# Attention and mixture of experts: the layer norm of input 2 moves into the selection of phase 1

**Profile.** How to read it: one execution, slowest core, us unless ns; L and a number is a source line. 1 busy time by engine, 2 the same in 40 slices (tenths; PEclk the granted TensorE clock), 3 DMA queues, 4 the chain that set the end, 5 groups by cost and what they waited for, 6 DMA issues and landing times. The chain is left out here.

```text
span 1822.8 us, 40059 instructions
## 1 busy us (share of the span) xinstructions
PE 1769.0 (97%) x13200; PEld 1086.1 (60%) x13200; DVE 1381.7 (76%) x2986; ACT 992.6 (54%) x2010; POOL 370.0 (20%) x612
## 2 busy tenths in 40 slices
PE   7998999999999999999999999999999999999998
PEld 3444555555555555546645444878888887884443
DVE  5888887968778787788857555777777777777996
ACT  5535766246661566618844334666666666663332
POOL 0000000000000000001100771332323232224750
PEclk9999999999999999999999999999999999999999
DMA  9941433133331333316628885788888888867983
GB/s 365 398 155 36 109 60 60 44 88 67 58 65 43 85 63 68 79 65 116 113 79 195 300 290 189 261 297 301 287 294 288 299 287 290 305 213 261 303 277 117
DMA packets 277259, 331.34 MB, mean 182 GB/s; under 512 B 194216, under 2 KB 195752, under 8 KB 270000
## 3 DMA queue, kind: packets, MB, share of 16 engines
q1 hardware_dynamic: 253104, 189.66, 36.8%
q0 software_dynamic: 24064, 140.52, 21.5%
HBM read 216.87 MB, written 67.13 MB: 156 GB/s over the span
## 5 line engine op out<-in xcount | busy, mean ns | idle before, releaser
L475 POOL TENSOR_SCALAR erec<-erec 128x1 f32<-128x1 f32 x256 | 49.2, 192 | 854.3 <-DVE erec L961 853.0
L1917 DVE SCALAR_TENSOR_TENSOR wp<-raw,wp 128x2816 f16<-128x2816 f32 (+1 forms) x90 | 199.7, 2219 | 20.7 <-ACT wp L1719 20.7
L662 ACT ACTIVATE probs<-probs,nmx 128x512 f32<-128x512 f32 (+3 forms) x256 | 141.0, 552 | 81.1 <-DVE nmx L977 81.0
L2186 PE MATMUL fb<-tiles,wp 128*128 128x256 f16 (+1 forms) x1728 | 169.5, 255 | 0.0
L1719 ACT ACTIVATE wp<-raw 128x2816 f16<-128x2816 f32 (+1 forms) x90 | 165.5, 1839 | 3.9 <-DMA raw<-in_w13s 3.8
L2202 PE MATMUL fb<-wp,rhp 128*128 128x512 f16 (+3 forms) x864 | 163.9, 343 | 0.0
L2186 PEld LDWEIGHTS fb<-tiles,wp 128*128 128x128 f16 x1728 | 144.7, 98 | 16.1
L1922 DVE SCALAR_TENSOR_TENSOR wp<-raw,wp 128x1536 f16<-128x1536 f32 (+1 forms) x92 | 114.6, 1245 | 48.6 <-ACT wp L1724 48.5
L1778 ACT ACTIVATE rhp<-rhf 128x256 f16<-128x256 f32 (+1 forms) x144 | 54.8, 381 | 174.7 <-DVE rhf L1993 174.7
L887 DVE SCALAR_TENSOR_TENSOR small<-rl,iw,small 128x128 f32<-128x128 f32 x240 | 124.7, 546 | 15.6 <-ACT rl L605 15.6
L1082 PE MATMUL pair<-kiT,qiT 128*128 128x128 f16 (+3 forms) x624 | 107.9, 298 | 15.1 <-ACT rl L605 4.5
(11 more groups left out here) (327 smaller groups left out, 3586.1 us busy)
## 6 DMA issues: line engine op xcount, KB each, us to landing
raw<-in_w13s SPq DMA_DIRECT2D x42, 512.0 KB, 5.4
sorted_scratch<-zrow SPq DMA_DIRECT2D x20, 1024.0 KB, 13.4
tiles<-sorted_scratch SPq DMA_DIRECT2D x32, 512.0 KB, 6.7
expert_scratch<-later SPq DMA_DIRECT2D x32, 512.0 KB, 3.6
raw<-in_w2s SPq DMA_DIRECT2D x44, 256.0 KB, 3.2
xt<-in_x SPq DMA_DIRECT2D x20, 256.0 KB, 5.5
oT<-in_wqi SPq DMA_DIRECT2D x4, 1024.0 KB, 7.8
wo<-in_wmod SPq DMA_DIRECT2D x4, 1024.0 KB, 11.7
```

The source lines that it names most:

```text
L662: act.activation(probs[:, span(t)], probs[:, span(t)], ACT.Exp, scale=-1.0, bias=nmx[:, t:t + 1], accum_out=esum[:, t:t + 1]).then_inc(s[" ...
L1917: dve.scalar_tensor_tensor(out=wp13[:, slot, LO, 0:width], in0=raw13[:, slot, 0:width], scalar=SW, in1=wp13[:, slot, HI, 0:width], op0=ALU ...
L2186: ins = pe.matmul(HB[u][ct][0:m, g, 0:w], wp13[:, u, a, a0:a0 + m], xT[:, u, c * KT + k, 0:w], start=(n == 0), stop=(n == 11))
```

**Old kernel.**

| | us |
|---|---|
| median of 3 runs (lowest, highest) | 1826.45 (1822.83, 2636.15) |
| the profiled execution's own time | 1824.8 |
| its span in the profile | 1822.8 |
| TensorE (PE) busy | 1769.0 (97%) |
| VectorE (DVE) busy | 1381.7 (76%) |
| ScalarE (ACT) busy | 992.6 (54%) |

**Task.**

```python
h = _layernorm(x) * (1 + ca) + sa                # x: 4 inputs of 512 rows x 512
qi = hadamard(h @ wq_idx)                        # 16 heads of 128
ki = hadamard(h @ wk_idx); iw = h @ w_iw
I = einsum('bth,bhts->bts', iw, relu(einsum('bthd,bsd->bhts', qi, ki)))
idx = top_k(where(causal, I, NEG), 64)           # per row, of up to 512 keys
q = (h @ wq).reshape(B, S, H, hd); k = h @ wk; v = h @ wv
p = softmax(q . k[idx] * hd ** -0.5)             # over the 64 selected keys
x = x + ga * ((p @ v[idx]).reshape(B, S, H * hd) @ wo)
h = _layernorm(x) * (1 + cb) + sb
x = x + gb * ffn(h)                              # shared expert + 4 of 16 experts
```

**Change tried.** For phase 1 alone (`LATE = (1,)`), the statistics and normalisation of input 2 leave heads 2, 4, 6 and 8 and run on VectorE ahead of rounds 0 and 1 of the selection; ScalarE's `ln_sd` moves behind the heads. TensorE's transposes move from the end of the heads to behind the sixth half head of the output projection, and `kv` moves behind the eight half heads of tile 3. The modulation uses four buffers (two of them in `probs`), and VectorE takes the low parts ahead of round 4. Two loops of TensorE are written out.

```diff
@@ -240,6 +240,7 @@
 
 
         LNS = 2 * B
+        LATE = (1,)
 
         def ln_part(m, part, k):
             return hT[m % 2][:, part, k, :] if m < B else wide[:, part, k, (m - B) * S:(m - B + 1) * S]
@@ -564,6 +565,19 @@
                         src = probs[:, (k - 2) * S:(k - 1) * S]
                     act.activation(ln_part(0, HI, k), src, ACT.Copy).then_inc(s["ln_hi"], 1)
 
+            def ln_affine_late(m):
+
+                parts = [rl[:, 0, :], rl[:, 1, :], probs[:, 0:S], probs[:, S:2 * S]]
+                act.wait_ge(s["acc_ok"], 4 * H * m)
+                act.wait_ge(s["ph_lo"], 4 * H * (m - 1))
+                for k in range(KT):
+                    act.wait_ge(s["lnT_mm"], KT * m + k + 1)
+                    act.activation(parts[k], LNB[k][:], ACT.Identity, bias=modS[:, 0, k, m:m + 1],
+                                   scale=modS[:, 1, k, m:m + 1]).then_inc(s["ln_aff"], 1)
+                for k in range(KT):
+                    act.wait_ge(s["ln_aff"], KT * m + k + 1)
+                    act.activation(ln_part(m, HI, k), parts[k], ACT.Copy).then_inc(s["ln_hi"], 1)
+
             def kv_hi(b, which=range(3)):
                 parts = ((1, vv[:, b % 2, HI].rearrange("p t d -> p (t d)"), VB),
                          (3, kiT[:, HI, :], KIB), (4, kT[:, b % 2, HI, :], KB))
@@ -666,7 +680,7 @@
                     if ph == 1 and at(h, 2, 4, 6, 8):
                         act.wait_ge(s["row_mm"], 6)
                         split_hi(8 + h // 2)
-                    if at(h, 5 if ph == 1 else 4):
+                    if ph not in LATE and at(h, 4):
                         ln_sd(ph + 1)
 
                 def body(h, bi=bi, bs=bs, p_hi=p_hi, o_hi=o_hi, q_hi=q_hi, exps=exps, beside=beside):
@@ -715,7 +729,10 @@
                     some_first(act, body, ph)
                     p_hi(H - 1)
                     o_hi(H - 2, g - 1)
-                    ln_affine(ph + 1)
+                    if ph in LATE:
+                        ln_sd(ph + 1)
+                    else:
+                        ln_affine(ph + 1)
                 else:
                     last_q(0, 0)
                     last_q(1, 1)
@@ -723,6 +740,8 @@
                     ln_sd(B + 1)
                     o_hi(H - 2, g - 1)
                 o_hi(H - 1, g)
+                if ph in LATE:
+                    ln_affine_late(ph + 1)
                 if ph + 1 < B:
                     kv_hi(ph + 1)
                 elif not do_idx:
@@ -806,6 +825,13 @@
                     dve.wait_ge(s["ln_hi"], k + 1)
                     src = rl[:, k, :] if k < 2 else probs[:, (k - 2) * S:(k - 1) * S]
                     dve.tensor_tensor(ln_part(0, LO, k), src, ln_part(0, HI, k), ALU.subtract).then_inc(s["ln_lo"], 1)
+
+            def ln_lo_late(m):
+
+                parts = [rl[:, 0, :], rl[:, 1, :], probs[:, 0:S], probs[:, S:2 * S]]
+                for k in range(KT):
+                    dve.wait_ge(s["ln_hi"], KT * m + k + 1)
+                    dve.tensor_tensor(ln_part(m, LO, k), parts[k], ln_part(m, HI, k), ALU.subtract).then_inc(s["ln_lo"], 1)
 
             def kv_lo(b, which=range(3)):
                 parts = ((vv[:, b % 2].rearrange("p a t d -> p a (t d)"), VB), (kiT, KIB), (kT[:, b % 2], KB))
@@ -985,7 +1011,7 @@
                         rec(3, gs)
 
                 def beside(h, ph=ph):
-                    stats, norm = ((2, 4), (6, 8)) if ph == 1 else ((2, 3), (5, 6))
+                    stats, norm = ((), ()) if ph in LATE else ((2, 3), (5, 6))
                     if at(h, *stats):
                         for t in (2 * stats.index(h), 2 * stats.index(h) + 1):
                             ln_stats(ph + 1, t)
@@ -1042,7 +1068,8 @@
                     some_first(dve, body, ph)
                     p_lo(H - 1)
                     o_lo(H - 2, g - 1)
-                    ln_lo(ph + 1)
+                    if ph not in LATE:
+                        ln_lo(ph + 1)
                 else:
                     last_q(0, 0)
                     last_q(1, 1)
@@ -1059,7 +1086,12 @@
                     ln_lo(B + 2)
                     router_lo()
                 if do_idx:
-                    topk(bi, {2: lambda g=g, o_lo=o_lo: o_lo(H - 1, g)})
+                    midway = {2: lambda g=g, o_lo=o_lo: o_lo(H - 1, g)}
+                    if ph in LATE:
+                        midway[0] = lambda m=ph + 1: [ln_stats(m, t) for t in range(TT)]
+                        midway[1] = lambda m=ph + 1: ln_norm(m, stats=False)
+                        midway[4] = lambda m=ph + 1: ln_lo_late(m)
+                    topk(bi, midway)
                 if ph + 1 < B:
                     kv_lo(ph + 1)
                 if do_idx:
@@ -1331,7 +1363,8 @@
                 g = H * bs + H - 1
                 if do_idx:
                     some_first(pe, body, ph)
-                    ln_transpose(ph + 1, ph)
+                    if ph not in LATE:
+                        ln_transpose(ph + 1, ph)
                     pv_rows(g - 1)
                     pe.wait_ge(s["o_lo"], H * bs + H // 2)
                     pe.wait_ge(s["sm_ok"], 4 * (g + 1))
@@ -1341,14 +1374,22 @@
                     with pe.Fori(1, H // 4) as h:
                         out_head(h, False, False, range(3))
                     pv_rows(g)
-                    with pe.Fori(H // 4, H // 2) as h:
-                        out_head(h, False, False, range(3))
-                    if ph + 1 < B:
-                        kv(ph + 1)
+                    if ph in LATE:
+                        for h in range(H // 4, H // 2):
+                            out_head(h, False, False, range(3))
+                            if h == H // 4 + 1:
+                                ln_transpose(ph + 1, ph)
+                    else:
+                        with pe.Fori(H // 4, H // 2) as h:
+                            out_head(h, False, False, range(3))
+                        if ph + 1 < B:
+                            kv(ph + 1)
                     pe.wait_ge(s["o_lo"], H * (bs + 1))
                     out_head(0, True, False, (3,))
                     with pe.Fori(1, H // 2) as h:
                         out_head(h, False, False, (3,))
+                    if ph in LATE:
+                        kv(ph + 1)
                 else:
                     last_q(0, 0)
                     last_q(1, 1)
```

**After the run.** The kernel needs nearly the same time, 0.28% more.

| | before | after |
|---|---|---|
| median (us) | 1825.37 (7 runs, 1822.83 to 2636.15) | 1829.71 (7 runs, 1828.58 to 1832.48) |
| profiled execution, its span | 1824.8, 1822.8 | 1829.42, 1827.7 |
| PE busy | 1769.0 | 1770.0 |
| DVE busy | 1381.7 | 1382.2 |

The ratio is 1.0028, with a 95% interval of 1.0019 to 1.0037. By the ratio the change costs about 5 us, by the medians 4.3 us; the interval (3.5 to 6.8 us) holds both. One run of the kernel before that took 2636.15 us is left out of the ratio.

The account below looks back on a forecast made before the run. TensorE was taken to bound the kernel where the change acts; 4.4 us lost at the values and keys, less 0.4 us gained in the heads, gave 4 us, so 1830.5 us, range 1825 to 1837.

Parts of the forecast that it names:

- The wait for the low parts: End of phase 1: low parts ready at 569.4, TensorE at values and keys at 565.0, so 4.4 us lost.
- the row maxima of the last head: TensorE waits about 0.6 us for the softmax minimum before values and keys, swallowed by the longer wait.
- the normalised rows: TensorE waits about 0.6 us for them before values and keys, swallowed by the longer wait.
- VectorE's sequence: From 545.3: causal 0.9, statistics 3.3, round 0 3.7, normalisation 2.0, rounds 1 to 3 11.7, low parts 2.6; ready 569.4.
- The gain in the heads: Heads of phase 1: without statistics and normalisation, TensorE's idle time shrinks in three stretches, giving back about 0.4 us.
- the reading of the trace: Rows taken for the end of phase 1: values and keys started at 559.8, selection could start at 545.3 instead of 550.3.
- Nothing makes it up later: After the selection: it ends at about 586, before its readers, TensorE's work unchanged; the 4 us reach the end nearly whole.
- The prediction's way to slower by over 2%: After the new gap TensorE's clock falls to 1.2 GHz: 30 us of matmuls take 60, about 1860 us; slower, chance 0.02.

**Why the prediction was right in time, and where it had the wrong place.**

The kernel slowed from a median of 1825.4 to 1829.7 us (ratio 1.0028), because TensorE waits 3.0 us for the low fp16 parts of the layer norm, which the values and keys of input 2 need. VectorE takes these parts only ahead of round 4 of the selection (eight rounds of maximum and replacement), and nothing behind that wait makes it up. 1830.5 us was predicted: 4.0 us on top of 1826.45 us, the median of the first three runs of the kernel before. The medians of all runs lie 4.3 us apart.

**The wait for the low parts.** The prediction summed VectorE's work ahead of them against TensorE's work ahead of the values and keys, and came to 4.4 us lost. Measured from the last scores to the start of phase 2 it is 4.12 us: 3.18 us at the values and keys, 0.7 us for the row maxima of the last head and 0.2 us for the normalised rows. The prediction had put 0.6 us to each of the last two and held that the longer wait swallows them. So it is: they shorten the wait at the values and keys, and VectorE's sequence sets the 4.12 us. From the start of its selection (322.44) to the last low part (346.19) it needed 23.75 us, where the prediction added up 24.1; that is the 0.3 us between 4.4 and 4.12. That the wait is the cause is shown by runs: with the low parts one round earlier the wait vanished and the kernel took 1825.97 us (ratio 1.0002), with them two rounds later the wait was 10.37 us and the kernel took 1838.81 us. So the place in VectorE's order is the cause. The amount of work there is not, as it was the same in these runs, and TensorE's new order explains at most 0.9 us of the stretch, what was left when the wait was gone.

**The gain in the heads.** 0.4 us was predicted from the idle time of TensorE beside the layer norm, and 0.36 us came; the kernels with this work out of the heads took 149.46 to 149.48 us for them, those with it 149.79 to 149.84. VectorE lost about 5 us of work there, but TensorE sets the pace of the heads, so nearly all of it was slack.

**The wrong phase.** The step that failed is the reading of the trace: the rows were taken from the end of phase 2 and called phase 1. The real one lies 220 us earlier. Durations are the same in both, each round 3.68 us and the 96 matmuls 4.03 us, so the sum survived. That was luck, as nothing in the prediction compared the two. The heads are not the same: in those of phase 1 TensorE is less busy (9.04 to 9.85 of 10 us from 170 to 280, against 9.65 to 9.97 from 392 to 462), and VectorE and ScalarE also split weights there; no run tells whether this is the reason. The gain could have been larger than read from phase 2. The name of the tile (`early` for input 2, `later` for input 3) would have told them apart.

**Nothing makes it up later.** The shift between the two traces is +2.73 us at the start of phase 2. This is the 4.12 us, less 0.36 us from the heads, less 1.03 us by which the changed kernel was already ahead at head 2, where its clock had come back earlier; the change doesn't act there. It is +2.72 us at the last scores of phase 3. The trace ends 4.9 us apart; the last 2.2 us came in late stages that the change doesn't touch, one of them with the granted clock at 0.84 in the stretch from 905 to 915 against 1.00 before. Such a clock there (0.83) also shows in the traces of two kernels without the wait, the one with the normalisation back in the heads and the one with only the values and keys late, so it isn't put down to the change. The medians, 4.3 us apart, are the better measure than this one pair.

**The clock.** The prediction's way to slower by over 2% was that the new gap brings TensorE down to 1.2 GHz for the 30 us behind it. The 3.0 us gap left the granted clock at 1.00. With the low parts two rounds later, and so a 10.4 us gap, it did fall to half, but the price was 1.66 us, not 30. The danger was real and its size was overdrawn: matmuls began again at 354.79, and the granted clock was 0.50 up to 357 and 1.00 from 359 on. By the Trainium skill ("TensorE: Matmul & The Clock Gate", Part 1: The HAM clock gate), the clock is gated to half by default and activity releases the gate; the rows of the run with the long gap agree (0.65, 0.84 and 1.00 in three stretches of 10 us, from 345 on).

**What to carry to other kernels.**

When work moves onto an engine that runs a long fixed sequence, list who reads its result and when, and put it at the last place in the sequence that is still early enough: here one place earlier (a round of 3.7 us) took the kernel from 1829.71 to 1825.97 us, no slower than before within the noise. Moving work off an engine with slack gained little here, 0.36 us for about 5 us of work, however busy the engine looked. Before pricing a stage from a trace, confirm by a tile or buffer name that it is that stage, above all where stages repeat.

**What the runs showed of the hardware.**

A gap of 3.0 us in TensorE's matmuls left its granted clock at full speed, 2.4 GHz; one of 10.4 us took it to 1.2 GHz (granted clock 0.50 from 349 to 357; mean 0.65 from 345 to 355 and 0.84 in the next 10 us), and the first 96 matmuls behind it took 5.56 instead of 3.90 us.

In the run with the normalisation back in the heads, TensorE waited 1.04 us for the transposing DMA of the last head, where the changed kernel waited for nothing. The transposes were issued at the same time in both (321.27 and 321.26 us), so the transfer itself landed later. No run tells whether that comes from the edit or is scatter from one execution to the next.
